# Block sums taken step by step on GpSimd, and another order behind the time steps

**Profile.** One profiled execution on the slowest core, in us unless ns is written; L12 is line 12 of the kernel. 1 busy time (PEld: TensorE's weight loads), 2 busy tenths in 40 slices (PEclk: granted clock), 3 DMA queues, 4 the chain that ended last, 5 costly groups with the idle time before them and its releaser, 6 DMA issues.

```text
span 3527.2 us, 296053 instructions
## 1 busy us (share of the span) xinstructions
PE 3439.5 (98%) x115469; PEld 3178.9 (90%) x115469; DVE 2816.7 (80%) x20699; ACT 2605.1 (74%) x23713; POOL 1478.5 (42%) x6169
## 2 busy tenths in 40 slices
PE   8989999999999999999999999999999999999978
PEld 4479999999999999999999999999999999999954
DVE  2068888888888888888888888888888888888876
ACT  3257777777777777777777777777777777777752
POOL 0024444444444444444444444444444444444421
PEclk9999999999999999999999999999999999999978
DMA  3000000000000000000000000000000000000001
GB/s 131 24 26 1 1 1 1 1 1 1 1 1 1 1 1 1 1 1 1 1 1 1 1 1 1 1 1 1 1 1 1 1 1 1 1 1 1 1 2 48
DMA packets 9433, 24.29 MB, mean 7 GB/s; under 512 B 556, under 2 KB 600, under 8 KB 8792
## 3 DMA queue, kind: packets, MB, share of 16 engines
q1 hardware_dynamic: 8832, 19.92, 1.6%
q10 hardware_dynamic: 88, 0.02, 0.0%
HBM read 15.75 MB, written 4.19 MB: 6 GB/s over the span
## 4 chain that ended last, share of the span: by engine, by line
PE 85%; DVE 7%; ACT 6%; issue 2%; DMA 0%; ACTq 0%; DVEq 0%; POOL 0%; POOLq 0%
PE psum L1187 46%; PE psum L1144 32%; PE psum L1114 5%; ACT tpart L583 2%; PE psum L1290 1%; ACT tfull L585 1%; DVE psum L895 1%; DVE tpart L852 1%; ACT qterm L558 1%; ACT pterm L554 1%; DVE psum L875 1%; DVE qnext L895 1%; DVE psum L887 0%; ACT qterm L547 0%; DVE wih L981 0%
## 5 line engine op out<-in xcount | busy, mean ns | idle before, releaser
L1187 PE MATMUL psum<-tpart,cpl 128*128 128x32 f16 (+1 forms) x65536 | 1966.8, 176 | 21.1 <-DVE tpart L852 14.5
L1187 PEld LDWEIGHTS psum<-tpart,cpl 128*128 128x128 f16 x65536 | 1781.8, 96 | 113.0 <-DVE tpart L852 22.8
L1144 PE MATMUL psum<-hpart,whh 128*128 128x32 f16 x49152 | 1553.3, 177 | 15.9 <-DVE hpart L828 12.0
L1144 PEld LDWEIGHTS psum<-hpart,whh 128*128 128x128 f16 x49152 | 1374.4, 96 | 38.3 <-DVE hpart L828 14.2
L852 DVE TENSOR_TENSOR tpart<-tfull,tpart 128x8 f16<-128x8 f32 x4096 | 682.1, 167 | 154.0 <-ACT tfull L585 11.4
L895 DVE TENSOR_REDUCE psum<-psum 128x8 f32<-128x24 f32 x3072 | 574.8, 188 | 110.1 <-PE psum L1187 3.7
L583 ACT ACTIVATE tpart<-psum 128x8 f16<-128x8 f32 x3072 | 527.3, 172 | 90.5 <-DVE psum L895 18.4
L585 ACT ACTIVATE tfull<-psum 128x8 f32<-128x8 f32 x3072 | 526.4, 172 | 0.0
L583 ACT ACTIVATE tpart<-qnext 128x8 f16<-128x8 f32 x1024 | 213.5, 208 | 312.4 <-DVE qnext L895 312.4
L505 ACT ACTIVATE rz<-gates 128x16 f32<-128x16 f32 x1024 | 241.1, 235 | 267.5 <-DVE gates L787 267.0
L547 ACT ACTIVATE qterm<-psum 128x16 f32<-128x16 f32 x3072 | 413.6, 202 | 0.0
(11 more groups left out here) (153 smaller groups left out, 4449.8 us busy)
## 6 DMA issues: line engine op xcount, KB each, us to landing
xrow<-in_x_dram SPq DMA_DIRECT2D x4, 1024.0 KB, 11.7
out_dram<-space SPq DMA_DIRECT2D x16, 256.0 KB, 2.0
wih<-in_L_cond_W_ih_dram SPq DMA_DIRECT2D x3, 1024.0 KB, 10.2
space<-in_L_cond_W_hh_dram SPq DMA_DIRECT2D x1, 3072.0 KB, 19.1
space<-in_L_cond_coupling_dram SPq DMA_DIRECT2D x1, 1024.0 KB, 19.3
xrow<-in_cond_dram SPq DMA_DIRECT2D x1, 1024.0 KB, 4.7
wih<-in_L_cond_Wk_dram SPq DMA_DIRECT2D x1, 1024.0 KB, 5.7
wih<-in_L_cond_Wo_dram SPq DMA_DIRECT2D x1, 1024.0 KB, 7.9
```

The source lines that it names most:

```text
L1144: mm = pe.matmul(gate_out[x][:, :, :, c * B:(c + 1) * B], whh[:, w, k, n * P:(n + 1) * P], copies_in(hpart[:, k, :, :]), start=(c == 0 and ...
L1187: mm = pe.matmul(stage_out[a][:, 0:reps, :, col:col + B], cpl[:, w, k, n * P:(n + 1) * P], copies_in(tpart[:, s % 2, k, :, :])[:, 0:reps, ...
```

**Timings so far.**

| What | Value |
|---|---|
| median of 3 executions | 3523.38 us (3521.14 to 3523.52) |
| profiled execution, its own time | 3529.05 us |
| its span in the trace | 3527.2 us |
| PE busy | 3439.5 us (98%) |
| DVE busy | 2816.7 us (80%) |
| ACT busy | 2605.1 us (74%) |
| POOL busy | 1478.5 us (42%) |
| chain that ended last | PE 85%, DVE 7%, ACT 6% |
| mean granted TensorE clock | 0.987 |

**Task.**

```python
# 1: GRU over time, h0 = cond
gi = x_t @ W_ih + b_ih;  gh = h @ W_hh + b_hh
r, z = sigmoid(i_r + h_r), sigmoid(i_z + h_z);  n = tanh(i_n + r * h_n)
h = (1 - z) * n + z * h                       # x += h for each t
# 2: four Runge-Kutta slopes a step of
dq = q - q**3 / 3 - p + x_t + tanh(q) @ coupling.T + bias;  dp = EPS * (q + ALPHA - BETA * p)
# x += q for each t
# 3: attention over 8 blocks of 64 steps
block_repr = x.reshape(B, 8, 64, D).sum(axis=2)
keys = rmsnorm(block_repr @ Wk.T) * rms_weight
attn = softmax(keys @ cond[1]);  attended = (attn * block_repr).sum over blocks
y = x + attended @ Wo.T;  x += layernorm(y) * gamma + beta
# 4: each row of x is sampled at positions given by cond, linear interpolation; x += sampled
```

**Modification.** GpSimd clears blk ahead of the steps and within each step adds the x of the step before to the column of its block; the last one follows behind the steps. VectorE's eight reductions go. TensorE makes the keys right behind the turned Wk and Wo. The first four transposes of x stand one by one in the chain behind them, and the next four behind the broadcast; ScalarE's evictions of them (row_out) stand likewise.

```diff
+        blk_by_time = wih_flat[:, 9 * D + P:9 * D + 2 * P].rearrange("p (c n) -> p n c", n=BLOCKS)
...
             pool.wait_ge(cpl_ready, 1)
+            pool.wait_ge(gi_mm, GROUPS)
+            pool.memset(wih_flat[:, 9 * D + P:9 * D + 2 * P], 0.0).then_inc(blk_ready, 1)
+            pool.wait_ge(blk_ready, 1)
+
+            def add_to_block(t):
+
+                pool.wait_ge(x2_ready, t + 1)
+                acc = blk_by_time[:, t // BLOCK, :]
+                return pool.tensor_tensor(acc, acc, xT[:, t, :, :].rearrange("p k b -> p (k b)"), ALU.add)
...
+                    if s == 2 and t >= 1:
+                        add_to_block(t - 1)
                     if s == 2 and gru <= T:
                         keep_part(1, gru)
...
             new_x(T - 1)
-            pool.wait_ge(gi_mm, GROUPS)
+            add_to_block(T - 1).then_inc(blk_ready, 1)
...
-            for b in range(2):
-                for n in range(K):
-                    row_out(b, n)
...
             act.activation(scratch[0:NB, :], pwork[0][0:NB, :], ACT.Square, accum_out=sumsq[:, :]).then_inc(sumsq_ready, 1)
+            row_out(0, 0)
             act.wait_ge(var_ready, 1)
             act.activation(root[0:NB, 0:1], newton[0:NB, 0, 0:1], ACT.Sqrt).then_inc(root_ready, 1)
+            row_out(0, 1)
             act.wait_ge(sexp_in, 1)
             act.activation(srow[:, 2, :, :], srow[:, 1, :, :], ACT.Exp).then_inc(sexp_ready, 1)
+            row_out(0, 2)
             act.wait_ge(proj_mm, 1)
             act.activation(proj4, pwork[2][0:B, :], ACT.Copy).then_inc(proj4_ready, 1)
+            row_out(0, 3)
             for b in range(B):
                 act.wait_ge(projb_mm, b + 1)
                 act.activation(projb[:, b, :], bounce[b], ACT.Copy).then_inc(projb_ready, 1)
+            for n in range(K):
+                row_out(1, n)
...
-            dve.wait_ge(x2_ready, T)
-            for n in range(BLOCKS):
-                dve.tensor_reduce(blk[:, :, :, n], xT[:, n * BLOCK:(n + 1) * BLOCK, :, :].rearrange("p t k b -> p k b t"),
-                                  AX.X, ALU.add).then_inc(blk_ready, 1)
+            dve.wait_ge(blk_ready, 2)
...
             pe.wait_ge(x2_ready, T)
-            for b in range(2):
-                for n in range(K):
-                    turn_x2(b, n)
-            pe.wait_ge(blk_ready, BLOCKS)
+            pe.wait_ge(blk_ready, 2)
             pe.wait_ge(mats_ready, 2 * K)
...
             mm.then_inc(keys_mm, 1)
+            turn_x2(0, 0)
+            turn_x2(0, 1)
             pe.wait_ge(score_ready, 1)
...
             mm.then_inc(attn_mm, 1)
+            turn_x2(0, 2)
             pe.wait_ge(att_ready, 1)
...
             mm.then_inc(proj_mm, 1)
-            pe.wait_ge(x2s_ready, 2 * K)
+            turn_x2(0, 3)
+            pe.wait_ge(x2s_ready, K)
             pe.wait_ge(proj4_ready, 1)
             for b in range(B):
                 pe.matmul(bounce[b], pick[:, b, :], proj4, start=True, stop=True).then_inc(projb_mm, 1)
+            for n in range(K):
+                turn_x2(1, n)
```

More of the change, by code:

```diff
@@ L1237, in turn_x2 @@
                     pe.wait_ge(x2s_ready, e - 1)
-                if 2 * K <= e < 2 * K + 2:
+                if K <= e < K + 2:
                     pe.wait_ge(projb_ready, B)
```

**After the run.** Change in run time: -0.15%.

| | Kernel before | Changed kernel |
|---|---|---|
| median | 3523.29 us (22 runs, 3520.47 to 3524.47) | 3518.12 us (22 runs, 3514.07 to 3520.70) |
| profiled execution, its span | 3529.05 us, 3527.2 us | 3514.07 us, 3512.2 us |
| ratio | | 0.9985, 95% interval 0.9979 to 0.9992 |

The change makes the kernel faster by 5.2 us, 0.15%. The two profiled executions are 15.0 us apart in span, three times that: the one before lies 5.8 us above its median and the one after 4.1 us under its own. So the traces are read here stretch by stretch, and every stretch is compared in several of them.

What follows compares the result with a forecast made beforehand. TensorE was taken to bound the time steps, with a chain of engines waiting for each other behind them. Terms 8.8 + 2.4 - 0.4 - 0.6 - 2.8 = 7.4 us, less about 0.5 us in the steps, gave 3516.5 us, range 3511.5 to 3522.

Steps and rivals of the forecast that it cites:

- The 512 additions are free: Within the time steps: GpSimd's additions, 113 us of work, fit its 0.29 us waits for ScalarE's rz; 0 to 1 us on the path.
- The feared case: In the steps: additions disturb VectorE or delay the kept half by 0.03 us a step, 15 us, thus 3531 us; slower had 0.08.
- The start of the keys: Behind the steps: without VectorE's block sums the keys wait only for ScalarE's eviction of turned Wk and Wo, 8.8 us earlier.
- The keys at the high level: Keys product behind the steps: at the 2.4 GHz level about 4 us in place of 6.38, 2.4 us gained.
- The two transposes inside the chain: Behind the keys: the third transpose costs 0.4 us in a gap; the fourth and its eviction hold the projection's broadcast about 0.6 us.
- The four transposes behind the broadcast: Between broadcast and square root: last four transposes and evictions take some 6.3 us where 3.5 us passed, 2.8 us lost.

**Why the prediction was nearly right in time, and where its steps missed.**

The forecast was 3516.5 us, a gain of 7 us; measured were 3518.12 us against 3523.29 us, a gain of 5.2 us. A gain within 0.2% of the time had been given slightly less chance (0.44) than a larger one (0.48). The direction and most of the mechanism held. The forecast had the chain behind the steps shorter by 7.4 us. In the traces it became shorter by 9.9 and 10.7 us, as one term was too large and two gains were left out, and 2 to 3 us were lost at a place that the forecast didn't look at, the start of the steps. So that the total came out near is in part luck.

**The main cause.** GpSimd's sums take VectorE's eight reductions (14.54 us) off the path. The keys product starts 6.7 and 7.1 us behind the last new x in two traces of the changed kernel, in place of 14.8, and with TensorE idle for only 0.8 to 0.9 us ahead of it in place of 4.24 us it runs at the 2.4 GHz level (granted clock 1.00 in place of 0.56): 3.59 us in place of 6.38. The square root of the layer norm, at the end of this chain, comes 34.4 and 35.2 us behind the last new x and 45.1 us before: 9.9 to 10.7 us. (In three more traces with VectorE's reductions it came at 43.6 to 45.0 us.) By medians it is seen when the cost of the additions is on both sides. With the additions into an unread tile and the old chain the kernel took 3526.79 us, the changed kernel on the same chip 3516.54 us, 10.3 us less. With one small GpSimd operation more in both, which takes away a pause at the start, they took 3521.93 and 3514.90 us, 7.0 us less. So the chain is worth 7 to 10 us.

**The 512 additions are free: right, as far as the runs can tell.** They were put into the 0.29 us in which GpSimd waited for ScalarE, at 0 to 1 us in sum. The steps take 3164.8 to 3166.5 us in the six traces with additions, 3166.0 and 3167.6 us in the two without, and with the additions into an unread tile and no pause at the start the kernel took 3521.93 us against 3522.86 us before, at most 2.8 us more by its interval. The feared case, 15 us lost in the steps, is excluded.

**The start of the steps: missed.** The forecast had no term for the clearing of blk ahead of the steps. In all four traces of kernels with the additions and without a small operation ahead, GpSimd pauses 10.5 to 11.3 us between the clearing at 192 to 194 us and its first tensor_tensor, and VectorE waits 2.0 to 2.8 us for it. With one small tensor_tensor issued ahead of GpSimd's wait for the last input product both are gone, and the changed kernel takes 3514.90 us, 8.0 us less than before in place of 5.2 and 6.1. Before the change this first tensor_tensor was the next thing in GpSimd's queue from 31 us on, and GpSimd's configuration entry stood there too, at 31.5 us; a pause of this length would have passed unseen within the wait of 170.6 us. The Trainium skill, GPSIMD Engine Reference, section Instruction dispatch, says that the first call of freshly loaded GpSimd code also pays for a load of about 6 us that no instruction in the profile shows; the trace agrees in kind (the configuration entry stands at 194.3 us, just ahead of the pause, and the pause is put down to no engine), with 10.5 to 11.3 us here in place of 6. That the pause is such a load is an inference that no run here tests; that it hangs on the first tensor_tensor and not on the clearing is what the run shows.

**The start of the keys: right, a little too early.** 8.8 us were forecast and 8.1 and 7.7 us came, as turning Wk and Wo took 6.00 and 6.50 us in place of 5.41: TensorE was at the low level for more of it (granted clock 0.60 and 0.56 in place of 0.67).

**The keys at the high level: right.** 2.4 us were forecast and 2.8 came. With the sums alone and the old order they also took 3.62 us; in the four traces where VectorE's reductions leave TensorE idle for 3.6 to 8.9 us ahead of them they took 5.32 to 6.38 us.

**The projection: left out.** It took 5.54 and 5.83 us in place of 6.32, a gain of 0.5 to 0.8 us.

**The two transposes inside the chain: about right.** From the product of the scores to the projection 3.46 us pass in place of 3.24, 0.2 us lost where 0.4 were forecast, and from the projection's end to its broadcast 1.33 in place of 0.76, 0.6 us as forecast.

**The four transposes behind the broadcast: mis-sized, with a gain beside them left out.** 2.8 us were forecast as given back between the broadcast's last eviction and the square root. It is 5.48 and 5.60 us there in place of 3.47, so 2.0 and 2.1 us. The forecast had taken 1.1 us for each group of four, alternating with ScalarE's evictions; but the groups ran back to back, sixteen transposes in 3.37 us, 0.84 us for four, though the granted clock was 0.50 to 0.54 for all but their last 0.5 us. And the broadcast ahead of them ran at the high level, 3.69 us in place of 5.35: its last eviction ended 4.33 us behind its start in place of 5.99. This 1.7 us takes up most of ScalarE's new work. It doesn't bring the square root forward by itself, as VectorE, which the square root waited for before, needs 7.5 us from its first addition to its last moment in all three traces. From the start of the broadcast to the square root it is 9.81 and 9.93 us in place of 9.46, a loss of 0.35 and 0.47 us. ScalarE's table load now ends 0.3 and 0.5 us behind VectorE's last moment, where it had been early by 2.1 us. Why the clock stood high in the broadcast isn't settled: with the sums alone, where no transposes fill the waits, the broadcast took 3.67 us, and with the order alone 3.70.

**What each half is worth.** The sums alone, in the old order, took 3520.79 us, 1.8 us less than before with an interval that includes nothing gained; the order alone, with VectorE's reductions, 3525.08 us, 2.5 us more with an interval that includes nothing lost. Together they took 3516.54 us on the same chip. In the traces the square root comes 8.3 us earlier with the sums alone and 0.4 us earlier with the order alone; with the sums in place the order gives 1.5 to 2.4 us more. Most of the shorter chain is thus the sums', but no median shows either half clear of noise.

**The difference of 15 us between the two first traces** is no effect of the change to some 4 us: a second trace of the same changed kernel has 91.29 us from the first transpose of the normalized tiles to the end where the first has 87.48, for the same 224 products and transposes at a mean granted clock of 0.88 and 0.92. The Trainium skill, TensorE: Matmul & The Clock Gate, Part 1, says that how many products run slow differs from one execution of a kernel to the next; these two traces agree, with 3.8 us. The trace before is itself slower than its median by 5.8 us. Two traces that lie near their medians, those of the kernels with the small operation ahead, tell more: from the last new x to the end 136.2 us pass with the old chain and unread additions (3521.84 us, median 3521.93) and 130.3 with the changed one (3515.18 us, median 3514.90), so 6 us, where the medians are 7.0 apart. With 2 to 3 us lost at the start this fits the 5.2 us measured, within the scatter of the runs.

**What to carry to other kernels.**

Work can be moved for nothing into a wait of an engine that stands behind another, if the wait is there in each step and longer than the work; 512 additions of 0.23 us cost no measurable time here. When a small setup instruction with a late wait is put ahead of GpSimd's first tensor_tensor, look at what used to happen unseen during the old wait, and issue one small tensor_tensor earlier. Price a product behind a shortened idle time at the clock level that it will then have, and read a change of a few microseconds from medians and from stretches of more than one trace, not from two spans.

**What the runs showed of the hardware that was not expected.**

- GpSimd's first tensor_tensor comes 10.5 to 11.3 us after the instruction ahead of it when it hasn't been reached earlier; reached at 31 us and waiting there, it starts 0.2 us after its input (202.10 us before). The clearing of blk runs at once (0.20 us at 194.05) and doesn't take the pause on itself.
- Two executions of one program differ by 3.8 us in the same 90 us of alternating transposes and products, with TensorE's mean granted clock at 0.88 against 0.92 there (0.66 against 1.00 in one stretch of 10 us) and VectorE's busy time the same, 57.34 us.
- Fourteen 128x128 transposes back to back took 2.90 us at a mean granted clock of 0.51, 0.83 us for four, where a group of four alone took 1.12 us at 0.50.
